# A decoder layer with routed experts: the products of the one-hot lists on two engines, and other work moved to the end of routing

**Profiler page.** The page is one execution under the profiler, slowest core; times in us unless marked ns, Lnnn a source line. Parts: engine busy times, 40 slices in busy tenths (PEclk is TensorE's granted clock), DMA queues, the critical chain, the costliest instruction groups (busy, mean ns, idle before and its releaser), DMA issues.

```text
span 1473.3 us, 27200 instructions
## 1 busy us (share of the span) xinstructions
PE 1291.2 (88%) x8124; PEld 928.1 (63%) x8200; DVE 1011.0 (69%) x3262; ACT 708.5 (48%) x1866; POOL 603.9 (41%) x858
## 2 busy tenths in 40 slices
PE   4389899899899899989989989885799999999990
PEld 3256576576576566566567656563588888888870
DVE  5768767767767767767867875769555555555556
ACT  1166646657646656666665664755222222222220
POOL 2135424524524523442542542422444444444434
PEclk9589999999999999999999999997799999999995
DMA  4300000001001001000000000056266666777657
GB/s 154 108 1 15 30 16 29 30 1 44 30 1 44 4 28 33 13 30 30 16 30 30 15 2 30 1 215 187 78 151 150 148 150 148 149 148 150 149 106 232
DMA packets 79947, 107.67 MB, mean 73 GB/s; under 512 B 12896, under 2 KB 49248, under 8 KB 79680
## 3 DMA queue, kind: packets, MB, share of 16 engines
q1 hardware_dynamic: 66176, 87.25, 20.9%
q0 software_dynamic: 13632, 18.69, 7.5%
HBM read 83.87 MB, written 22.05 MB: 72 GB/s over the span
## 4 chain that ended last, share of the span: by engine, by line
PE 67%; DVE 16%; ACT 8%; issue 6%; DMA 2%; SPq 1%; POOL 0%; DVEq 0%; POOLq 0%; ACTq 0%
PE PS L731 13%; PE PS L642 10%; PE PS L753 9%; PE PS L626 7%; PE PS L553 6%; PE PS L616 5%; ACT arena L823 4%; DVE arena L1048 3%; PE PS L488 3%; PE PS L543 2%; ACT w2H L799 2%; PE PS L745 2%; PE PS L514 2%; PE PS L480 2%; DVE w1H L1057 1%
## 5 line engine op out<-in xcount | busy, mean ns | idle before, releaser
L1426 POOL TENSOR_SCALAR arena<-arena 128x512 f32<-128x512 f32 (+3 forms) x512 | 276.5, 544 | 416.6 <-DVE arena L1053 413.2
L823 ACT ACTIVATE arena<-arena 128x512 f32<-128x512 f32 (+3 forms) x512 | 285.4, 558 | 158.3 <-DVE arena L1048 153.9
L1048 DVE CUSTOM_DVE_ANT_0 arena<-PS,cst 128x512 f32<-128x512 f32 (+3 forms) x512 | 244.0, 477 | 10.4 <-PE PS L616 10.2
L626 PE MATMUL PS<-cst,arena 128*128 128x128 f32 x1280 | 225.2, 289 | 19.0 <-ACT arena L842 10.4
L626 PEld LDWEIGHTS PS<-cst,arena 128*128 128x128 f32 x1280 | 142.5, 143 | 101.4 <-issue 47.4
L616 PE MATMUL PS<-w2H 64*128 64x512 f32 (+3 forms) x1536 | 190.6, 354 | 12.5 <-DVE arena L1048 12.1
L1463 POOL DMA_INDIRECT sum_rows<-arena,scatter_l x71 | 112.5, 1585 | 182.8 <-DVE arena L1324 160.8
L929 ACT ACTIVATE hT<-PS 128x512 f32<-128x512 f32 x71 | 42.5, 599 | 275.9 <-PE PS L745 275.9
L616 PEld LDWEIGHTS PS<-w2H 64*128 64x128 f32 x1536 | 116.2, 188 | 77.3 <-DVE arena L1048 48.5
L842 ACT ACTIVATE arena<-PS 128x512 f32<-128x512 f32 (+3 forms) x256 | 110.3, 431 | 113.0 <-PE PS L626 113.0
L642 PE MATMUL PS<-arena 128*64 128x512 f32 (+3 forms) x1024 | 155.4, 444 | 8.9 <-DVE w2H L963 8.1
(11 more groups left out here) (167 smaller groups left out, 2243.3 us busy)
## 6 DMA issues: line engine op xcount, KB each, us to landing
arena<-in_b SPq DMA_DIRECT2D x142, 256.0 KB, 4.4
arena<-in_xT SPq DMA_DIRECT2D x8, 512.0 KB, 3.8
arena<-in_cT SPq DMA_DIRECT2D x8, 512.0 KB, 4.8
arena<-in_x SPq DMA_DIRECT2D x8, 512.0 KB, 3.9
x_rows<-arena SPq DMA_DIRECT2D x8, 512.0 KB, 3.7
sum_rows<-arena SPq DMA_DIRECT2D x8, 512.0 KB, 4.1
arena<-in_W1T SPq DMA_DIRECT2D x1, 4096.0 KB, 24.1
arena<-in_W3T SPq DMA_DIRECT2D x1, 4096.0 KB, 16.6
```

The costliest lines, as they stand in the source:

```text
L626: last = nc.tensor.transpose(PS[:, 4 + e, j * P:(j + 1) * P], prob[:, u % BUFS, j * P:(j + 1) * P], ident)
L823: A(prob[:, b, 0:n], prob[:, b, 0:n], ACT.Exp, bias=smin[:, b:b + 1], scale=-1.0, accum_out=ssum[:, b:b + 1]).then_inc(a_e, 1)
L1048: V.tensor_tensor_reduce(prob[:, b, 0:n], PS[:, score_bank(r, u), 0:n], cst[:, C_MASK + SEQ - n:C_MASK + SEQ], 1.0, 3.0 * FAR, ALU.add, AL ...
L1426: G.tensor_scalar(prob[:, b, 0:n], prob[:, b, 0:n], sinv[:, b:b + 1], 1.0, ALU.mult, ALU.mult).then_inc(g_n, 1)
```

**Old kernel.**

| what | value |
|---|---|
| median of three runs | 1476.55 us (1472.25 to 1477.11) |
| the profiled execution's own time, and its span | 1475.09 us, 1473.3 us |
| busy over the span: PE, DVE, ACT, POOL | 88%, 69%, 48%, 41% |
| list chunks, 1020.6 to 1044.3 us: busy of PE, DVE, ACT, POOL | 9.12, 21.37, 6.35, 16.21 us |
| one product on ScalarE, 128x584 (L911), 8 of them | 0.79 us |
| one small ScalarE operation, 128x32 (L899) | 0.23 us |
| one rounding of 128x1024 on ScalarE (L870), 8 of them | about 1.0 us |
| ScalarE's last read of a W2 rest ahead of the chunks (L879) | starts 1019.30 us, 0.60 us |
| the four operations that find the expert of each tile (L1247 to L1251) | 1013.78 to 1015.84 us |
| sums and reciprocals of the gates (L1228, L1229) | 1010.81 to 1011.41 us |
| wait of VectorE for the prefix matmuls (L1218) | 0.70 us |
| last read of a W2 rest after the chunks (L879) | 1050.29 us, 0.60 us |
| first matmuls on gathered tokens (L724) | 1052.01 us |

**Reference program.**

```python
def _moe(x, Wg, W1, b1, W2, b2, W3, b3):
    xt = x.reshape(-1, H)                                   # 4096 x 256
    gout = xt @ Wg.T                                        # 4096 x 8
    topv, topi = jax.lax.top_k(gout, K)                     # K = 2
    w = jax.nn.softmax(topv, axis=-1)
    comb = jnp.einsum('tke,tk->te', jax.nn.one_hot(topi, E, dtype=x.dtype), w)
    g = jnp.einsum('th,efh->etf', xt, W1) + b1[:, None, :]
    v = jnp.einsum('th,efh->etf', xt, W2) + b2[:, None, :]
    h = jax.nn.silu(g) * v
    eo = jnp.einsum('etf,ehf->eth', h, W3) + b3[:, None, :]
    out = jnp.einsum('eth,te->th', eo, comb)
    return out.reshape(Bm, Sm, Hm)
...
x = _layernorm(x + attn(x))
x = _layernorm(x + xattn(x, ctx, ctx))
x = _layernorm(x + moe(x))
```

**Change tried.**

- Of the eight columns of a chunk, GpSimd multiplies five and ScalarE the other three, one operation for each, ahead of the product that ScalarE already made.
- The four operations that find the expert of each tile go from before the chunks to after them, ahead of VectorE's wait for the last chunk's matmuls. Their scratch tile lies elsewhere.
- Ahead of the read of the last gate logits, `w1_rest` runs for four experts and not eight; the other four come after the lists are written. ScalarE's `round_w1` of these four goes from around the transposes of x2 to between the reads of the W2 rests.
- Two of the gate operations run before the wait for the prefix matmuls; two of ScalarE's `round_w2` run after the exponential.

```diff
+POOL_HOT = 5
...
+        past = xgT_space[:, 0:LIST_COLS * NE].rearrange("p (t e) -> p t e", e=NE)
...
-        past = view(1, LIST_COLS, NE)
-        used[1] -= LIST_COLS * NE
...
             rest_w2(0)
             for _, job, k in epilogue().table:
                 read(epilogue(), job, k)
-                if (job, k) == ("x2T", 0):
-                    round_w1(NE // 2)
-            for e in range(NE // 2 + 1, NE):
-                round_w1(e)
             rest_w2(1)
-            for e in range(NE // 2, W2_EARLY):
-                round_w2(e)
+            round_w2(NE // 2)
             act.wait_ge(r_gap, 1)
             A(gates[:, :, 1], gap, ACT.Exp).then_inc(r_e, 1)
+            for e in range(NE // 2 + 1, W2_EARLY):
+                round_w2(e)
             act.wait_ge(s_w2end, 16)
             for e in range(W2_EARLY, NE):
                 round_w2(e)
-            for e in range(2, 6):
-                rest_w2(e)
+            rest_w2(2)
+            round_w1(4)
+            round_w1(5)
+            rest_w2(3)
+            round_w1(6)
+            rest_w2(4)
+            round_w1(7)
+            rest_w2(5)
 
             for c in range(ROWTILES * TOPK // HOT):
                 low = C_LANE + 2 + c * HOT // ROWTILES
                 if c >= 2:
                     act.wait_ge(r_list, c - 1)
                 act.wait_ge(r_tile, c + 1)
+                for m in range(POOL_HOT, HOT):
+                    A(code_hot[:, c % 2, m, LIST_COLS:], tile_hot[:, c % 2, m], ACT.Copy, scale=float((c * HOT + m) % ROWTILES))
                 A(code_hot[:, c % 2, :, 0:LIST_COLS], tile_hot[:, c % 2], ACT.Copy, scale=cst[:, low:low + 1]).then_inc(r_low, 1)
...
                 if job == "gate":
-                    for e in range(NE):
+                    for e in range(NE // 2):
                         w1_rest(e)
                 read(r, job, k)
...
+            ve.wait_ge(r_e, 1)
+            done(V.tensor_scalar(gate_a, gates[:, :, 1], 1.0, None, ALU.add))
+            done(V.reciprocal(gate_b, gate_a))
             ve.wait_ge(r_pre, 1)
...
-            ve.wait_ge(r_e, 1)
-            done(V.tensor_scalar(gate_a, gates[:, :, 1], 1.0, None, ALU.add))
-            done(V.reciprocal(gate_b, gate_a))
             done(V.tensor_tensor(gate_a, gates[:, :, 1], gate_b, ALU.mult))
...
-            done(V.tensor_tensor(past, cst[:, C_IOTA:C_IOTA + LIST_COLS].unsqueeze(2).to_broadcast([P, LIST_COLS, NE]),
-                                 ca.unsqueeze(1).to_broadcast([P, LIST_COLS, NE]), ALU.is_ge))
-            done(V.tensor_reduce(expert_f, past, AX_X, ALU.add))
-            done(V.tensor_scalar(expert_f, expert_f, float(NE - 1), None, ALU.min))
-            done(V.tensor_copy(expert[:, :], expert_f))
...
                 V.tensor_tensor(lane_hot[:, c % 2], cst[:, C_IOTA:C_IOTA + P].unsqueeze(1).to_broadcast([P, HOT, P]),
                                 lane_f[:, cols].unsqueeze(2).to_broadcast([P, HOT, P]), ALU.is_equal).then_inc(r_lane, 1)
+
+            done(V.tensor_tensor(past, cst[:, C_IOTA:C_IOTA + LIST_COLS].unsqueeze(2).to_broadcast([P, LIST_COLS, NE]),
+                                 ca.unsqueeze(1).to_broadcast([P, LIST_COLS, NE]), ALU.is_ge))
+            done(V.tensor_reduce(expert_f, past, AX_X, ALU.add))
+            done(V.tensor_scalar(expert_f, expert_f, float(NE - 1), None, ALU.min))
+            done(V.tensor_copy(expert[:, :], expert_f))
 
             ve.wait_ge(r_list, ROWTILES * TOPK // HOT)
...
             done(V.tensor_scalar(choice_hot[:, :, 0], choice_hot[:, :, 1], -1.0, 1.0, ALU.mult, ALU.add))
+            for e in range(NE // 2, NE):
+                w1_rest(e)
...
-                G.tensor_tensor(code_hot[:, c % 2, :, LIST_COLS:], tile_hot[:, c % 2],
-                                cst[:, first:first + HOT].unsqueeze(2).to_broadcast([P, HOT, LIST_COLS]),
+                G.tensor_tensor(code_hot[:, c % 2, 0:POOL_HOT, LIST_COLS:], tile_hot[:, c % 2, 0:POOL_HOT],
+                                cst[:, first:first + POOL_HOT].unsqueeze(2).to_broadcast([P, POOL_HOT, LIST_COLS]),
                                 ALU.mult).then_inc(r_high, 1)
```

**Predicted.** VectorE was taken to bound the kernel from attention's end to the first gathered tokens, TensorE the expert stage; four savings less ScalarE's lateness and the tile experts' overrun summed to -9.4 us, giving 1467 us, range 1463 to 1472.

**After the run.** The edit hardly moved the run time (-0.48%).

The changed kernel took 1467.78 us (median of six runs, 1466.12 to 1469.37), against 1475.07 us for the kernel before on the same chip. The ratio is 0.9952 with a 95% interval of 0.9937 to 0.9967, that is 4.9 to 9.3 us less. The profiled execution's span went from 1473.3 to 1464.3 us.

A forecast was written before the change was run, and what follows sets the result against it.

The forecast's parts named there:

- term at the gate: Logits read: with four rests ahead, VectorE waits for a gate that comes about 0.9 us earlier; -2.8 us.
- loss on ScalarE: Before the chunks: four more roundings make ScalarE reach the first about 1.3 us late, of which 0.7 stays.
- term of the chunks: Chunks: GpSimd's product takes 1.3 us, a chunk 2.1 not 2.78; -4.7 us over seven, last product 0.6 sooner.
- The two gate operations that went into the wait for the prefix matmuls: Between logits and chunks: two gate operations fill the wait for the prefix; -0.6 us.
- The experts of tiles behind the chunks: Leaving the path ahead of the chunks saves 2.05 us; outlasting the shortened last wait costs 0.6.
- The late rests under the first gather: After the lists: the four late rests (4.5 us) fit under the first gather of 4.96 us, just so.
- The slower end: Late rests and gather issues exclude one another (3.9 us lost), tile one-hots stay at 1.73 us: about 1477 us.

**Why the prediction was right in its total and wrong in three of its sizes.**

The forecast was 1467 us, by a sum of -9.4; the kernel took 1467.78 us, 7.3 us under the median of before (interval of the ratio: 4.9 to 9.3 us). In the traces the first gathered tokens reach TensorE 8.9 us earlier, counted from the end of the attentions, and 8.3 us of this are left at the end of the span. That 1467 was met so closely is partly luck. The forecast was counted down from 1476.55 us, the median of three runs, where six runs give 1475.07, so that the gain of the medians is smaller than the 9.4 forecast. And in the sum too small a term at the gate (by 1.2 us) and a loss on ScalarE that did not come (0.7) made up for a term of the chunks that was too large by 2.35.

**The main cause** is that VectorE's path from the last layer norm to the token lists got shorter, while the expert stage, which TensorE bounds, only moved: it took 369.05 us before and 369.06 after. Three parts carry it, each undone by itself: with all eight rests of W1, and the four roundings on ScalarE that go with them, ahead of the gate again the first tokens came 4.04 us later, with GpSimd's share at eight columns again 3.03 us later, and with the experts of tiles ahead of the chunks again 1.48 us later. Together this is 8.55 of the 8.91 us. The two gate operations that went into the wait for the prefix matmuls were not undone alone (forecast: -0.6); the stretch between the logits and the chunks shortened by 2.60 us, 0.54 more than the 2.06 us of the tile experts.

**The gate: forecast -2.8, measured -4.0 us.** The step had VectorE wait for a gate that comes 0.9 us earlier because no rounding stands between ScalarE's two reads. That wait came about, and TensorE's idle time ahead of the gate went from 1.77 to 0.83 us. What the step left out is the gate's own matmuls, sixteen in 3.09 us before and in 1.92 us in the changed kernel. Busy times around them in the kernel before (columns: stretch and its length in us; busy of PE, PEld, DVE, ACT, POOL with counts; granted clock as a share of full speed; DMA share; GB/s):

```profile
996.00:1000.00 4.00, 2.23 (x17) 1.89 (x15) 4.00 (x5) 3.10 (x5) 0.00 (x0) 0.95 0.78 262
1000.00:1004.00 4.00, 2.16 (x11) 2.07 (x10) 4.00 (x4) 4.00 (x6) 0.00 (x0) 0.50 0.00 0
```

The same in the changed kernel:

```profile
996.00:1000.00 4.00, 2.52 (x22) 2.22 (x20) 3.51 (x8) 3.00 (x5) 0.00 (x0) 1.00 0.62 209
```

So before, the clock fell from its upper level (1.00, that is 2.4 GHz) to its lower one (0.50, 1.2 GHz) while the matmuls ran, from 999.07 to 1002.16 us; in the changed kernel they were through at 999.35, at 1.00. With one rounding put back between the reads, idle time and matmuls were 1.77 and 3.00 us again, at a granted clock of 0.60, and the logits came 2.03 us later. The clock is no sure gain: with all rests ahead of the gate TensorE stood idle for the same 1.77 us, and the matmuls took 1.92 us at 1.00; there the clock fell only after them. What sets the moment of the fall stays open.

**The chunks: this step failed in its size. Forecast -5.3 us with the last product, measured -2.95** (from the first one-hot to the list read 23.68 us before, and 20.73 with the tile experts put back ahead of the chunks, so that in this stretch only the split differs). The step had it that GpSimd's product of five columns takes 1.3 us, barely longer than the lane one-hot of 1.14 us, so that a chunk takes 2.1 us. The product took 1.64 us and the chunk 2.41. The step saw that VectorE's tile one-hot waits for GpSimd; it did not see that GpSimd first waits for VectorE's lane one-hot. So the three follow one another: 0.77 for the tile one-hot, 1.14 for the lane one-hot (from its start to that of the next operation; its row shows 1.21), and about 0.5 of the product that nothing hides. A product of eight columns ended 1.03 us after the lane one-hot, one of five columns 0.66 us: only this part shrank with the columns. (The tile one-hot ended 0.63 us after the product by the rows, where the forecast read 0.7; that changes nothing.) The 219 elements taken from GpSimd made its product 0.37 us shorter (2.01 to 1.64), not three eighths of 2.01, since the first 1.02 us of either is no work on elements at that rate: 365 elements at 0.37/219 us each are 0.62 us. With the lane one-hot cut in two, GpSimd got in after the first half: the same product took 1.10 us, the tile one-hot 0.75 us unhindered, and the second half was held up in its place; the chunk stayed at 2.48 us.

The Trainium skill, page "SBUF — State Buffer", section "SBUF: two separate sides", says that VectorE and GpSimd have one pair of ports in common, locked for a whole instruction, and that a VectorE operation with two inputs in SBUF takes part in this against a GpSimd operation that reads SBUF. The traces agree in both directions: 1.73 and 1.35 us for a tile one-hot that takes 0.77 us alone, and 1.64 us for a product that takes 1.10 when an operation of VectorE ends earlier.

**The experts of tiles behind the chunks: right.** Forecast -2.05 ahead of the chunks and 0.6 given back, since they outlast the last wait. Put back ahead of the chunks they cost 2.08 us there, VectorE waited 1.96 us for the last matmuls again, and the list read, counted from the first one-hot, came 0.61 us sooner (20.73 against 21.34 us in the changed kernel).

**ScalarE's later arrival: too dear in the forecast.** With four roundings more to do ahead of the chunks it was put at 1.3 us late, of which 0.7 would stay. ScalarE began the first chunk's products 0.69 us after the one-hot was there, and the first matmuls waited for it. Nothing of that stayed: the one-hot that needs those matmuls done is that of two chunks later, and it started on time: from the second on the tile one-hots follow one another at 2.41 us. Three small products took 0.57 us together, 0.19 each and not 0.22.

**The late rests under the first gather: right, but not for free in every row.** They ended 0.21 us ahead of TensorE's first matmuls on tokens (4.63 us for four, as ahead of the gate, 4.62). No slack is left in that: in three of the kernels tried (one rounding between the reads, lane one-hots in halves, tile experts ahead of the chunks) the profile names the last rest, and not the gather, as what released these matmuls, also 0.21 us after it. Two gather issues of GpSimd took 1.97 and 1.94 us meanwhile, where 0.97 and 0.95 us were measured without the rests beside them; the rests were not slowed. The second tile's tokens came 4.25 us after the first, and TensorE waited 1.17 us for them. That did not reach the end: from the first tokens to the first down product it took 10.06 us in the kernel before, in the changed one, and in the one with the rests ahead of the gate. In the changed kernel a higher clock went with the later tokens, as busy times and granted clock of this stretch show (columns as above):

```profile
1042.40:1052.46 10.06, 7.44 (x35) 5.23 (x35) 4.36 (x13) 4.08 (x7) 3.44 (x4) 1.00 0.64 144
```

The same stretch with the rests ahead of the gate:

```profile
1043.24:1053.30 10.06, 8.80 (x34) 6.46 (x35) 4.35 (x13) 4.07 (x7) 1.89 (x2) 0.83 0.59 135
```

At a granted clock of 0.83 TensorE is busy for 8.80 us and waits little; at 1.00 it is busy for 7.44 and waits for the gather. That both come to 10.06 us is a coincidence of two effects, not a rule: in the other four kernels with the late rests the stretch took 9.56 us at 1.00, and 10.15, 10.15 and 10.28 us at 0.83. At the lower clock the late rests thus seem to cost 0.1 to 0.2 us; no run tried this by itself.

The slower end that was named with the forecast had two parts. Exclusion between late rests and gather issues did occur, but one-sided and at two issues only, 1 us each, where 3.9 us had been set, for which no row was given. Tile one-hots that stay at 1.73 us did not occur. The sum for that end was off as well: a loss of 3.9 and no gain of 4.7 in the chunks make 1475.7 us, or 1476.3 without the 0.6 of the last product, and not 1477.

**What to carry to other kernels.**

Where VectorE operations with two inputs in SBUF alternate with GpSimd operations on SBUF, as here, add their times as one queue before moving work between them: an operation that looks slow on GpSimd may be waiting for VectorE, and cutting its work by three eighths shortened only the part after that wait, from 1.03 to 0.66 us. Work that nothing needs yet is best put into a wait whose length is known from the timeline, and checked against that wait as it will be after the change. For gains of some 2 us in a kernel whose first 980 us vary by 5 us from trace to trace, count the landmarks of the trace from a point behind the varying part.

**What had not been expected of the hardware.**

- GpSimd's product of 128x365 took 1.64 us beside a lane one-hot of 1.14 us and 1.10 us beside two halves of it; here its time depends on when VectorE's operation ends.
- Gather issues of GpSimd took 0.95 to 0.97 us with VectorE idle, and 1.94 to 1.99 us beside VectorE's subtractions of 128x1024, in all five traces of kernels with the late rests; the subtractions themselves kept their 4.63 us for four. In the Trainium skill's page "SBUF — State Buffer", section "SBUF: two separate sides", the lock that a VectorE operation with two inputs in SBUF takes part in is one against a GpSimd operation that reads SBUF. These issues read their row numbers from `gather_l`, which lies in SBUF, so the rows would fit that, with about 1 us for each of two issues; which part of an issue waits is not shown by any run.
- After the same idle time of 1.77 us the same sixteen matmuls of TensorE took 3.09, 3.00 and 1.92 us in three kernels; in the first two the granted clock fell while they ran, in the third after them.
